# Attention heads carried over chunk boundaries, two units of codes per chunk, squares added on GpSimd

### Which function is being tuned?

```python
def dequant_nvfp4(W_packed, scales, block=32):
    idx = jnp.stack([W_packed & 15, W_packed >> 4 & 15], axis=-1).reshape(N, -1)
    return (NVFP4_LUT[idx].reshape(N, K // block, block) * scales[:, :, None]).reshape(N, K)

def _L1_attn_ref(x, wq, bq, wk, bk, wv, bv, gq, gk, w_mix, wo, bo):     # x: (8, 256, 256), 16 heads of 128
    q = _rmsnorm(x @ wq.T + bq, gq).reshape(B, L, H, D)
    k = _rmsnorm(x @ wk.T + bk, gk).reshape(B, L, H, D)
    v = (x @ wv.T + bv).reshape(B, L, H, D)
    k_sh, v_sh = k[:, idx], v[:, idx]                                    # 16 sequence shifts
    q_all = jnp.stack([q] + [jnp.roll(q, c, axis=-1) for c in [1, 2, 4, 8]], axis=0)
    scores = jnp.einsum('cblhd,bslhd->blhsc', q_all, k_sh) * D ** (-0.5)
    attn = jax.nn.softmax(jnp.einsum('blhsc,c->blhs', scores, w_mix[0]), axis=-1)
    return jnp.einsum('blhs,bslhd->blhd', attn, v_sh).reshape(B, L, H * D) @ wo.T + bo

x = x + 0.5 * _L0_ffn_ref(_layernorm(x), L0_ffn_...)       # FP4 weights
x = x + _L0_attn_ref(_layernorm(x), L0_attn_...)
x = x + 0.5 * _L0_ffn_ref(_layernorm(x), L0_ffn_...)
x = x + 0.5 * _L1_ffn_ref(_layernorm(x), L1_ffn_...)       # 32 experts, top 6, and shared ones
x = x + _L1_attn_ref(_layernorm(x), L1_attn_...)
x = x + 0.5 * _L1_ffn_ref(_layernorm(x), L1_ffn_...)
```

### Which lines change?

Three parts. In the second attention the split of all four chunks is made once, in the block of the norms, and kept (k.xn_high, k.xn_low); the heads then run on over the chunk boundary, so that step 14 and 15 of a chunk already prepare heads 0 and 1 of the next, and the sum of a chunk is added in step 1 of the next. In the block of the norms, the forms (products of the input with the folded matrices) are taken two chunks ahead. In the first stage each iteration handles two units of codes, ScalarE takes the squares of the next chunk in the middle of its iteration, and the split folded matrices have two buffers. In the five standing layer norms GpSimd adds the squares of the two feature halves, and the variance is then four matmuls per chunk, not eight.

```diff
@@ first stage: ScalarE
                 signs(0)
                 signs(1)
+                take_square(0)
                 for c in range(NCH):
-                    take_square(c)
                     take_root(c)
-                    store(c)
+                    if c + 1 < NCH:
+                        signs(2 * c + 2)
                     if c >= 1:
                         take_high(c - 1)
-                    signs(c + 2)
+                    take_head(4 * c)
+                    store(2 * c)
+                    take_head(4 * c + 1)
+                    if c + 1 < NCH:
+                        signs(2 * c + 3)
+                        take_square(c + 1)
+                    take_head(4 * c + 2)
                     if c >= 1:
                         split_high(c - 1)
-                    for h in range(4 * c, 4 * c + 4):
-                        take_head(h)
-                store(NCH)
-                signs(NCH + 2)
+                    take_head(4 * c + 3)
+                    if c + 1 < NCH:
+                        store(2 * c + 1)
                 take_high(NCH - 1)
-                store(NCH + 1)
-                signs(NCH + 3)
-                store(NCH + 2)
                 split_high(NCH - 1)
+                store(2 * NCH - 1)
...
@@ first stage: VectorE
                 for c in range(NCH):
                     make_diag(c)
-                    take_bits(c + 2)
+                    if c + 1 < NCH:
+                        take_bits(2 * c + 2)
                     if c >= 1:
                         low_part(c - 1)
                     scale_chunk(c)
                     if c + 1 < NCH:
                         centre(c + 1)
-                    take_values(c + 1)
-                    if c < 2:
-                        for h in range(4 * c + 8, 4 * c + 12):
+                    take_values(2 * c + 1)
+                    if c + 1 < NCH:
+                        for h in range(4 * c + 4, 4 * c + 8):
                             make_circ_g(h)
+                        take_bits(2 * c + 3)
                     if c >= 1:
                         split_low(c - 1)
+                    if c + 1 < NCH:
+                        take_values(2 * c + 2)
...
@@ first stage: SyncE
-                    if u >= 5:
-                        store_folded(u - 5)
+                    if u == 6:
+                        store_folded(0)
...
-                store_folded(NCH - 1)
-                sp.wait_ge(m_stored, 16 * NCH)
+                for g in range(1, NCH):
+                    store_folded(g)
...
@@ layernorm
                 def sum_var(c):
-                    pe.wait_ge(square_done, C0 + c + 1)
+                    pe.wait_ge(squares_summed, C0 + c + 1)
...
                     for t in range(NT):
-                        for kt in range(KT):
-                            last = nc.tensor.matmul(var[c % 2][:, t:t + 1], square[:, c, kt, t * P:(t + 1) * P],
-                                                    k.mean_mat[:, 0:1], start=kt == 0, stop=kt == KT - 1)
+                        last = nc.tensor.matmul(var[c % 2][:, t:t + 1], square_sum[:, c, t * P:(t + 1) * P],
+                                                k.mean_mat[:, 0:1], start=True, stop=True)
...
+                def sum_squares(c):
+                    pool.wait_ge(square_done, C0 + c + 1)
+                    nc.gpsimd.tensor_tensor(square_sum[:, c], square[:, c, 0], square[:, c, 1], ALU.add
+                                            ).then_inc(squares_summed, 1)
+
+                for c in range(NCH):
+                    sum_squares(c)
+                    if split and c == NCH - 1:
+                        low_part(pool, 0)
+                if split:
+                    low_part(pool, 1)
+                    low_part(pool, 2)
...
@@ near_attention, norms
                     forms(0)
+                    forms(1)
                     for c in range(NCH):
                         norms(c)
-                        if c + 1 < NCH:
-                            forms(c + 1)
+                        if c + 2 < NCH:
+                            forms(c + 2)
                         spread_norms(c)
...
-                    take_high(0)
                     for c in range(NCH):
-                        if c + 1 < NCH:
-                            take_high(c + 1)
+                        take_high(c)
+                    for c in range(NCH):
...
+                    products(0)
+                    for c in range(NCH):
+                        if c + 1 < NCH:
+                            products(c + 1)
+                        invert_roots(c)
...
@@ near_attention, heads
+        def later(c, m, b, by):
+
+            h = 4 * m + b + by
+            if isinstance(h, int) and h >= HEADS:
+                return None if isinstance(c, int) and c == NCH - 1 else (c + 1, h - HEADS)
+            return c, h
...
+            prologue()
+            for c in range(NCH):
+                chunk_of_steps(c)
+            epilogue()
...
@@ near_attention, heads: TensorE
                 def step(c, m, b):
-                    h = 4 * m + b
-                    if ahead(m, b, 1):
-                        scores(c, h + 1, (b + 1) % 2)
-                    if ahead(m, b, 2):
-                        keys(c, h + 2)
-                        values(c, h + 2, b % 2)
-                    turn_probs(c, h, b % 2)
-                    if ahead(m, b, 2):
-                        queries(c, h + 2)
-                    if not (isinstance(h, int) and h == 0):
-                        project_out(c, h - 1, first=isinstance(h, int) and h == 1)
-                    context(c, h, b, ahead(m, b, 2))
-
-                with pe.Fori(0, NCH) as c:
-                    program(pe, c, prologue, step, lambda c: project_out(c, HEADS - 1, final=True))
+                    nxt, new = later(c, m, b, 1), later(c, m, b, 2)
+                    if nxt:
+                        scores(*nxt, (b + 1) % 2)
+                    if new:
+                        keys(*new)
+                        values(*new, b % 2)
+                    turn_probs(c, 4 * m + b, b % 2)
+                    if new:
+                        queries(*new)
+                    if last_one(c, m, b):
+                        project_out(*last_one(c, m, b))
+                    context(c, 4 * m + b, b, bool(new))
+
+                program(pe, prologue, step, lambda: project_out(NCH - 1, HEADS - 1))
...
@@ near_attention, heads: VectorE
+                    if isinstance(h, int) and h == 1 and not (isinstance(c, int) and c == 0):
+                        add_chunk(c - 1)
...
+                        if isinstance(h, int) and h == HEADS - 1:
+                            take_scale(c + 1)
...
```

More of the change, by code:

```diff
@@ L179, in _ @@
                                      ).then_inc(scale_in[b], 16)
-                store_folded(NCH - 1)
-                sp.wait_ge(m_stored, 16 * NCH)
+                for g in range(1, NCH):
+                    store_folded(g)
+                for b in range(2):
+                    sp.wait_ge(m_stored[b], 16 * (NCH // 2))
             @block.tensor
@@ L430, in _ @@
                 make_circ()
-                for h in range(8):
+                for h in range(4):
                     make_circ_g(h)
@@ L586, in _ @@
                     low_part(dve, NCH - 1)
[L588 to L592, removed]
+            @block.gpsimd
+            def _(pool):
+                def sum_squares(c):
[9 more added lines that the diff above has]
+                    low_part(pool, 2)
 def feed_forward(nc, k, tag, w_gu, w_dn, func, expert_raw, expert_split):
@@ L2102, in near_attention @@
         two = lambda name, shape, dt=F32: [one(f"{name}{i}", shape, dt) for i in range(2)]
-        xc_high, xc_low = one("xc_high", [P, KT, CH], F32R), one("xc_low", [P, KT, CH], F32R)
+        x_high, x_low = (lambda c: k.xn_high[:, :, chunk(c)]), (lambda c: k.xn_low[:, :, chunk(c)])
         mask, vec, b_out = one("mask", [P, 2, SEQ]), one("vec", [P, 5, HEADS]), one("b_out", [P, KT])
@@ L2121, in near_attention @@
             prods, prod_sum, diag = tmp("prods", [P, 2, KT, CH]), tmp("prod_sum", [P, 2, CH]), tmp("near_diag", [P, TILES, P])
-            x_high, x_low = (((near, tmp(f"x_{s}", [P, KT, CH], F32R))) for s, near in (("high", xc_high), ("low", xc_low)))
             block = nc.Block()
@@ L2149, in forms @@
                                     hi, lo = form_high[:, side, w], form_low[:, side, w]
-                                    nc.tensor.matmul(out, hi, x_high[c % 2][:, kt], start=kt == 0, stop=False)
-                                    nc.tensor.matmul(out, hi, x_low[c % 2][:, kt], start=False, stop=False)
-                                    last = nc.tensor.matmul(out, lo, x_high[c % 2][:, kt], start=False, stop=kt == o)
+                                    nc.tensor.matmul(out, hi, x_high(c)[:, kt], start=kt == 0, stop=False)
+                                    nc.tensor.matmul(out, hi, x_low(c)[:, kt], start=False, stop=False)
```

(197 more changed lines are left out.)

91 lines of the change are left out of this document (19 added, 72 removed).

### Where does the old version spend its time?

One profiled execution on the slowest core, in us unless ns is written; L12 is line 12 of the kernel. 1 busy time (PEld: TensorE's weight loads), 2 busy tenths in 40 slices (PEclk: granted clock), 3 DMA queues, 4 the chain that ended last, 5 costly groups with the idle time before them and its releaser, 6 DMA issues. The chain is left out here.

```text
span 3023.6 us, 47803 instructions
## 1 busy us (share of the span) xinstructions
PE 2719.0 (90%) x13794; PEld 2233.5 (74%) x13794; DVE 1781.2 (59%) x2690; ACT 1422.3 (47%) x2946; POOL 758.4 (25%) x650
## 2 busy tenths in 40 slices
PE   6399988888989799988999987989999897899998
PEld 5388866777877588855787765978889795677776
DVE  4445546777868444555555544767767675645554
ACT  2244435666767444432333332656656564333333
POOL 1140002222222320000444323222222222033433
PEclk7699988999999899988999987999999998999999
DMA  5445531100101145525777731323223230577777
GB/s 168 172 135 194 192 118 30 34 29 28 36 28 36 49 158 195 191 89 151 241 246 240 244 122 44 98 75 95 84 90 95 86 98 25 144 233 242 240 242 225
DMA packets 226957, 396.34 MB, mean 131 GB/s; under 512 B 24968, under 2 KB 54152, under 8 KB 225928
## 3 DMA queue, kind: packets, MB, share of 16 engines
q1 hardware_dynamic: 223048, 386.55, 40.8%
q10 hardware_dynamic: 3840, 8.92, 0.8%
HBM read 327.31 MB, written 68.07 MB: 131 GB/s over the span
## 5 line engine op out<-in xcount | busy, mean ns | idle before, releaser
L900 POOL TENSOR_TENSOR acted_f<-acted_f,w_all_f 128x512 f32<-128x512 f32 x222 | 288.3, 1299 | 602.7 <-ACT acted_f L977 588.4
L2365 POOL TENSOR_TENSOR probs_a<-probs_a,inverse_a 128x512 f32<-128x512 f32 x128 | 130.7, 1042 | 460.0 <-DVE inverse_a L2611 460.0
L769 DVE TENSOR_TENSOR prod_f<-acted_f,banks 128x512 f32<-128x512 f32 x128 | 88.0, 687 | 237.2 <-ACT acted_f L734 237.1
L1016 DVE TENSOR_TENSOR h_tail_f<-prod_f,h_tail_f 48x512 fp32r<-48x512 f32 x111 | 142.1, 1280 | 86.2 <-ACT h_tail_f L985 86.2
L983 ACT ACTIVATE h_high_f<-prod_f 128x512 fp32r<-128x512 f32 x111 | 70.3, 633 | 240.7 <-DVE prod_f L1006 235.0
L921 PE MATMUL banks<-xn_low_f,gu_f 128*128 128x512 f32 (+1 forms) x444 | 175.1, 394 | 0.0
L920 PE MATMUL banks<-xn_high_f,gu_f 128*128 128x512 f32 (+1 forms) x444 | 175.0, 394 | 0.0
L922 PE MATMUL banks<-xn_high_f,gu_f 128*128 128x512 f32 (+1 forms) x444 | 173.7, 391 | 0.0
L1008 DVE TENSOR_TENSOR prod_f<-acted_f,banks 48x512 f32<-48x512 f32 x111 | 76.8, 692 | 156.7 <-POOL acted_f L900 156.5
L1574 POOL TENSOR_TENSOR wi_low_a<-w_in_a,wi_high_a 128x256 fp32r<-128x256 f32 x66 | 56.9, 863 | 395.0 <-ACT wi_high_a L1815 395.0
L977 ACT ACTIVATE acted_f<-bank 128x512 f32<-128x512 f32 x111 | 66.5, 599 | 187.1 <-PE bank L922 187.1
(11 more groups left out here) (413 smaller groups left out, 8829.9 us busy)
## 6 DMA issues: line engine op xcount, KB each, us to landing
gu_f<-expert_split SPq DMA_DIRECT2D x333, 256.0 KB, 3.1
dn_f<-expert_split SPq DMA_DIRECT2D x222, 256.0 KB, 3.6
expert_split<-ex_split_f SPq DMA_DIRECT2D x104, 512.0 KB, 3.0
w_all_f<-combine_rows SPq DMA_DIRECT2D x111, 256.0 KB, 3.9
ex_raw_f<-in_split_raw SPq DMA_DIRECT2D x104, 256.0 KB, 3.4
wk_a<-expert_split SPq DMA_DIRECT2D x64, 256.0 KB, 2.7
wv_a<-expert_split SPq DMA_DIRECT2D x32, 512.0 KB, 3.7
wq_a<-expert_split SPq DMA_DIRECT2D x64, 256.0 KB, 2.7
```

Of the source, the lines that this page charges most:

```text
L900: nc.gpsimd.tensor_tensor(acted[i][z].unsqueeze(1), acted[i][z].unsqueeze(1), w_all[z, bass.ds(n & 1, 1)], ALU.mult).then_inc(weighted[i], 1)
L1016: nc.vector.tensor_tensor(h_tail[GT], prod[1][UT], h_tail[UT].bitcast(F32), ALU.subtract).then_inc(h_split[1], 1)
L2365: last = nc.gpsimd.tensor_tensor(probs[b][:, :, i], probs[b][:, :, i], inverse[b][:, i].unsqueeze(2).to_broadcast([P, 2, SEQ]), ALU.mult)
```

### What were the times without the change?

| | us |
|---|---|
| median of 3 runs (lowest, highest) | 3020.11 (3012.93, 3030.4) |
| profiled execution, its own time | 3025.43 |
| span of its profile | 3023.6 |
| PE busy in it | 2719.0 (90%) |
| DVE / ACT / GpSimd busy | 1781.2 / 1422.3 / 758.4 |
| first stage, 0 to 146 us: PE busy, granted clock, DMA | 77.79, 0.73, 172 GB/s |
| norms of the second attention, 1808 to 1855 us: PE busy, granted clock | 33.63, 0.79 |
| its heads, 1855 to 2545 us: PE busy, granted clock | 636.29, 0.96 |

### What did the forecast say?

TensorE was taken to bound the second attention's steady heads, at 9.33 us a head. Terms of -50, -8, -7 and -15 us summed to 80 us: 3020 - 80 = 2940 us, between 2916 and 2968 us.

### Did it help?

Change in run time: -3.2%.

The changed kernel takes 2926.3 us (median, 2920.01 to 2934.6), the one before 3025.26 us beside it; the ratio is 0.9679, 95% interval 0.9636 to 0.9722, some 97 us less.

What follows compares the result with a forecast made beforehand.

Steps and rivals of the forecast that it cites:

- The restart of a chunk: Heads of the second attention: each restart costs 17.8 us; carrying heads over three boundaries removes 53 us, net -50 us.
- the first split: Start of the second attention's heads' block: splitting the input there, about 2 us, is gone; counted within the -8 us.
- The way to end slower: TensorE waits in every step 1 for VectorE's add, order stays lost, first stage waits for transfers: some 3040 us, chance 0.02.
- Norms of queries and keys: Block of the norms: forms two chunks ahead break a four-engine round trip, 9.7 to 7.5 us a chunk; -8 us with split.
- Layer norms, 1.5 us from each of five: Half of a variance's sixteen passes (3.41 us) go, the first chunk waits for a 1.26 us GpSimd add: -7 us.
- each of five norms gains: Five layer norms: every one was claimed to gain about 1.5 us from the halved variance passes.
- First stage, -15 us: Two units in an iteration, kept near 21 us by TensorE's heads and transfers: 146 us becomes about 130 us.
- the left-over units 40 us: End of the first stage: units left over after the 20.6 us repeats need 40 us, and this part nearly vanishes.
- its 130 us: First stage: about 130 us forecast to remain of the 146 us.

### Why was the prediction right, and where it was off?

The main cause of the gain is that the second attention no longer starts anew at each of its four chunks of tokens: its heads' block fell from 674.7 to 621.4 us, 53 of the 99.5 us between the two profiled executions. With only the second attention changed the block took 624.0 us; with the input split once and kept, but the heads still restarted at each chunk, it took 662.4 us. So the carry over the boundary is worth 38 us, and the split that left the start of each chunk, together with writing out the loop over the chunks, about 12 us. The second cause is the first stage, 21 us on average.

- **The restart of a chunk was sized at 17.8 us, three of them at 53 us, less 1 us each for work moved into VectorE's steps: right.** From chunk to chunk the same head now comes after 150.4 us, not 167.2 us, which is 50 us for three boundaries, as forecast. The block as a whole came out at 53 us against 52 forecast (50, and 2 for the first split), and at 51 us with only the second attention changed. The step that now holds the sum of the chunk before takes 10.30 us, 0.97 us more than the others. The way to end slower, that the heads' order would be lost after it, did not come about: the next three steps take 9.45, 9.39 and 9.38 us, and then it is 9.33 us again.
- **What the restart cost was idle time and clock.** TensorE's idle time in the block fell from 50.9 to 18.2 us, and the same 3968 matmuls took 623.1 us at a mean granted clock of 0.97 and 602.8 us at 0.99. The clock of a block also varies by itself: the old code was busy 615.3 us at 0.98 in one of four executions. The three executions with the heads carried over were busy 602.8 to 605.3 us. A sum from idle time alone would have missed 20 of the 53 us.
- **Norms of queries and keys, 7.5 us a chunk in place of 9.7, -8 us together with 2 us for the first split of the heads: right.** The block fell from 51.5 to 45.9 us, 5.6 us against the 6 that are left without the split. The chunks now follow one another after 6.8, 6.8 and 7.2 us, where it had been 9.7, 8.2 and 9.7 us; so the step is shorter than estimated, and one of the three old ones was too.
- **Layer norms, 1.5 us from each of five: right in sum, wrong in each, and the sum by luck.** With GpSimd's sum in the norms alone the kernel gained 7.6 us (interval 1 to 15). But in the traces it comes from the two norms without a split, 3.4 us each on average (24.6 to 21.2). The price was off too: 3.41 us was the variance at the lower clock, the longest kind, while most took 1.84 us and now take 0.95 to 1.05 us. In the three norms with a split the variance was not what the chain waited for: they took 31.0 us before and 30.7 us after. ScalarE ran its instructions in the order of its program, and there the last square and the later roots stood behind a copy that waits for the chunk before. The row of such a norm in the changed kernel, with what ended the idle time ahead of it:

```profile
978.91 1.06 ACT L556 ACTIVATE xn_high_f<-scaled_f 128x1024 fp32r<-128x1024 f32 x1 [2.52 <-DVE scaled_f L587]
979.88 1.04 ACT L539 ACTIVATE square_f<-centred_f 128x1024 f32<-128x1024 f32 x1
980.82 0.24 ACT L543 ACTIVATE root_f<-banks,eps 128x4 f32<-128x4 f32 x1
```

  The chunk of that square had been centred at 976.7 us, 3.2 us before the square began. With the copy one turn later the three norms took 26.0 to 27.7 us, not 30.7. The step that failed is "each of five norms gains": the matmuls that become fewer were priced, and the wait that ends last was not looked up.
- **First stage, -15 us: the mechanism was right, the size too small.** The stage gained 21 us on average over several executions (143.3 to 122.1), 26.5 us in the profiled pair, and with only the first stage changed the kernel gained 27 us. With two units of weights between two reciprocals the interval went from 20.6 to 21.6 us in the pair, as forecast (21 us). The term that was mis-sized is the tail.

  The forecast gave the left-over units 40 us, a number that the reciprocals do not give: behind the last one there were 49.4 us (146.5 - 97.1), with the last iteration in them. And it said that the left-over part nearly vanishes, but did not carry this into its 130 us. A first reciprocal at 35.4 us and four intervals of 21 us make 119.4 us; the measured stage took 120.0 us, with 21.8 us behind the last reciprocal.

  Of the 27.6 us that the tail lost in the pair, some 15 lie behind the last of the folded heads (26.4 us before, 11.1 after), where the left-over units had been. The other 12 lie in the last iteration, where ScalarE had waited 8.82 us for a store of the folded matrices to free their one buffer. No run takes that wait away alone: with two buffers and later stores, but still one unit in an iteration, the store started late, the wait was 8.99 us, and the stage took 141.5 us. So that the second unit shortened the stage is shown only together with the store that now starts in time.

The three parts add up: alone they gave ratios of 0.9827, 0.9911 and 0.9975, a product of 0.9715, or 2939 us from 3025.3. The changed kernel has 0.9679, with an interval of 0.9636 to 0.9722 that holds that product. The gain was forecast at 80 us and measured at 97. Of these 17 us the mis-sized first stage explains about 6 by its average (21 less 15) and 11.5 by the profiled pair; the rest is within the intervals, and no run assigns it to a cause.

### What carries over to other kernels?

When a stage restarts a pipeline per chunk, subtract the steady steps from the interval between two chunk starts: that one number holds the idle time and the lost clock, and it forecast the gain of this block to within 2 us. Where work moves off the bottleneck, ask for each place which wait ends last there, in the order of each engine's own program; a copy that waits for a late result holds back all that stands behind it, needed or not. Size a serial tail by what will still be behind the last repeated event, not by what is taken out of it. And when a run is to rule out a wait, look in its trace whether the wait is gone: here it was not.

### What did the runs show of the hardware?

A VectorE multiplication of 0.69 us took 2.57 us while GpSimd subtracted, in the norms with a split, before and after the change (timeline after):

```profile
974.88 0.69 DVE L571 TENSOR_TENSOR diag_f<-ident,rstd_f 128x512 f32<-128x512 f32 x1
...
982.21 5.23 POOL L494 TENSOR_TENSOR xn_low_f<-scaled_f,xn_high_f 128x1024 fp32r<-128x1024 f32 x2
982.73 1.21 DVE L587 TENSOR_TENSOR scaled_f<-centred_f,bank 128x1024 f32<-128x1024 f32 x1
...
985.42 2.57 DVE L571 TENSOR_TENSOR diag_f<-ident,rstd_f 128x512 f32<-128x512 f32 x1
```

The multiplication at 985.42 us reads two tiles in SBUF and ends at 987.99 us, 0.55 us after GpSimd's second subtraction; the one at 982.73 us reads one operand from a PSUM bank and keeps its 1.21 us under the first. The Trainium skill, SBUF — State Buffer, section "Who interferes with whom", says that a VectorE instruction with two inputs in SBUF contends with a GpSimd instruction that reads SBUF, while one with at most one such input, outside its two-port modes, does not. By that rule both rows are as they should be: the trace agrees.

The same code took 549.5 to 562.4 us for the first attention and 136.9 to 146.5 us for the first stage from one execution to another. In windows over the first attention the same 2880 matmuls were busy 480 us at a granted clock of 0.96 in the kernel before, and 489 us at 0.94 in the changed kernel with the copies of the high part one turn later. A difference of 10 us in one stage of one trace is thus not yet an effect of a change. The gain of 53 us in the heads' block is well above this: that block took 668.9 to 674.7 us in four kernels with the old code and 621.4 to 624.2 us in three with the new.
